# Stage borders of a decoder layer on one core: output products per head in the last attention round, early context loads, the affine of the first mix tiles on VectorE, and the experts' first loads inside the mix

**Trace summary.** The page is one execution under the profiler, slowest core; times in us unless marked ns, Lnnn a source line. Parts: engine busy times, 40 slices in busy tenths (PEclk is TensorE's granted clock), DMA queues, the critical chain, the costliest instruction groups (busy, mean ns, idle before and its releaser), DMA issues. The chain is left out here.

```text
span 2303.4 us, 38297 instructions
## 1 busy us (share of the span) xinstructions
PE 2174.9 (94%) x13202; PEld 1917.7 (83%) x13202; DVE 1385.9 (60%) x2533; ACT 991.9 (43%) x2080; POOL 487.3 (21%) x474
## 2 busy tenths in 40 slices
PE   5999999999999999998687979999999999999998
PEld 4888888887888887887476759999999999999997
DVE  5666665556655566666366745425666666666466
ACT  3444444445444454444362221214666566665111
POOL 1222232223222222232123400740000000000451
PEclk9999999999999999999798989999999999999999
DMA  5233232222322121111433442755888888888675
GB/s 223 98 108 100 95 108 73 73 73 74 110 73 73 58 69 55 64 46 54 126 117 111 155 151 92 288 209 162 292 275 267 283 274 276 271 280 272 222 242 197
DMA packets 194883, 356.43 MB, mean 155 GB/s; under 512 B 9857, under 2 KB 128769, under 8 KB 184961
## 3 DMA queue, kind: packets, MB, share of 16 engines
q1 hardware_dynamic: 184576, 322.01, 43.0%
q0 software_dynamic: 10240, 33.56, 4.2%
HBM read 255.92 MB, written 91.23 MB: 151 GB/s over the span
## 5 line engine op out<-in xcount | busy, mean ns | idle before, releaser
L80 PE MATMUL attn_bank<-weights_w,weights_xt 128*128 128x512 f32 x768 | 310.1, 404 | 14.3 <-DVE attn_qk L675 5.0
L81 PE MATMUL attn_bank<-weights_w,weights_xt 128*128 128x512 f32 x768 | 303.8, 396 | 0.0
L82 PE MATMUL attn_bank<-weights_w,weights_xt 128*128 128x512 f32 x768 | 303.1, 395 | 0.0
L903 POOL TENSOR_TENSOR attn_rms<-attn_sums,all_neg_half 128x4 f32<-128x4 f32 x128 | 135.8, 1061 | 746.7 <-DVE attn_sums L671 746.7
L561 ACT ACTIVATE attn_probs<-attn_bank,attn_neg_max 128x256 f32<-128x256 f32 x256 | 119.3, 471 | 300.4 <-DVE attn_neg_max L694 300.4
L80 PE MATMUL moe_gate<-moe_hT,moe_g_w 128*128 (+1 forms) x736 | 208.6, 283 | 8.2 <-DMA moe_hT<-xt_scratch 8.2
L80 PE MATMUL moe_up<-moe_hT,moe_u_w 128*128 (+1 forms) x736 | 210.1, 286 | 0.7 <-DVE moe_u_w L2384 0.7
L2191 POOL DMA_INDIRECT all_rows<-slot_out,moe_slot x64 | 68.1, 1064 | 668.2 <-DMA slot_out<-moe_y 611.0
L82 PE MATMUL moe_gate<-moe_hT,moe_g_w 128*128 (+1 forms) x736 | 208.6, 283 | 0.0
L81 PE MATMUL moe_gate<-moe_hT,moe_g_w 128*128 (+1 forms) x736 | 208.5, 283 | 0.0
L82 PE MATMUL moe_up<-moe_hT,moe_u_w 128*128 (+1 forms) x736 | 207.6, 282 | 0.0
(11 more groups left out here) (329 smaller groups left out, 5704.8 us busy)
## 6 DMA issues: line engine op xcount, KB each, us to landing
moe_d_raw<-in_w_down SPq DMA_DIRECT2D x48, 768.0 KB, 5.8
moe_g_raw<-in_w_gate SPq DMA_DIRECT2D x48, 704.0 KB, 5.8
moe_u_raw<-in_w_up SPq DMA_DIRECT2D x48, 704.0 KB, 5.6
moe_hT<-xt_scratch SPq DMA_DIRECT2D x32, 1024.0 KB, 5.9
weights_xt<-xt_scratch SPq DMA_DIRECT2D x31, 1024.0 KB, 6.4
slot_rows<-attn_zeros SPq DMA_DIRECT2D x24, 1024.0 KB, 8.6
moe_x_rows<-slot_rows SPq DMA_DIRECT2D x32, 512.0 KB, 5.8
slot_out<-moe_y SPq DMA_DIRECT2D x32, 512.0 KB, 6.5
```

The source lines that it names most:

```text
L80: nc.tensor.matmul(out, a_hi, b_lo, start=start, stop=False)
L81: nc.tensor.matmul(out, a_lo, b_hi, start=False, stop=False)
L82: return nc.tensor.matmul(out, a_hi, b_hi, start=False, stop=stop)
L903: nc.gpsimd.tensor_tensor(rms[:, n, :], sums[:, n, :], neg_half[:, 0:HG], ALU.pow).then_inc(rms_ready, 1)
```

**Timings so far.**

| what | value |
|---|---|
| time, median of 3 runs | 2306.51 us (2306.25 to 2306.58) |
| profiled execution: its time, its span | 2305.17 us, 2303.4 us |
| busy PE / DVE / ACT / POOL | 2174.9 (94%) / 1385.9 (60%) / 991.9 (43%) / 487.3 (21%) us |
| mean granted TensorE clock | 0.982 |
| heads stage begins, mix begins, experts begin | about 1115, 1228 and 1367 us |

**Computes.**

```python
x = x + attn(layernorm(x), wq, wk, wv, wo, q_scale, k_scale)   # 16 heads of 128, rms-normed q and k
x = x + retention(layernorm(x), ctx, ctx, Wh, wg_w, wo_w, gn_gamma, gn_beta)
x = x + moe(layernorm(x))

# attn
q = einsum('bse,ehd->bshd', x, wq); k = ...; v = ...
attn = softmax(einsum('bqhd,bkhd->bhqk', rms(q), rms(k)))
return einsum('bqhd,hde->bqe', einsum('bhqk,bkhd->bqhd', attn, v), wo)

# retention: 4 heads of 128; one Wh for queries, keys and values
Q = einsum('bshd,hde->bshe', xh, Wh); K = ...(ctx); V = K
A = maximum(abs((Q K^T / sqrt(hd) * decay).sum(over the batch)), 1)
O = A V;  Y = (O - mean(O)) / sqrt(var(O) + 1e-3) * gn_gamma + gn_beta
return relu(x @ wg_w) * Y @ wo_w

# moe: router over 16 experts, the best 4 per token, inner width 352, and a shared expert of width 1408
probs = softmax(h @ router_w.T); top 4, renormalised
y = (silu(h @ w_gate[e]) * (h @ w_up[e])) @ w_down[e]
return routed + sigmoid(h @ sh_gate_w) * shared
```

**Patch.**

- Attention, last round: the output product is taken apart per head (`output_part`), each head's six matmuls following other work of the round, in two PSUM banks of their own (`end_bank`); the splitting of the second transposed tile moves behind the fourth head's probabilities and outputs.
- Heads: head weight 0 and its four context quarters are loaded during the last group of attention, into buffers that then exist already (`rows`, `hw_raw`); each quarter has a buffer of its own. The wait for the last layer-norm tiles moves from ahead of the queries to ahead of the last of them.
- Mix: the output weight is loaded at the end of the heads stage. The inverse deviation is computed for the first two tiles and then for the others. The affine of tiles 0 and 1 is done by VectorE in two instructions each, interleaved with the split of the output weight; the wait for that split moves behind the first gate product of round 1. At the end the two last output products go ahead of the layer-norm transposes of tiles 12 and 13, and the last router product is made in two halves.
- Mix to experts: the shared gate weight's three parts and the tokens of batch 0 are loaded during the mix, into buffers that outlive it; the transposes of the logits, their maximum and the exponentials move into the experts' stage, and so does the load of the Silu table, behind them.

```diff
+def early_context(rows, n):
+
+    return rows[:, 4 * n:4 * n + 4, E - P:E]
...
             load_xt((G - 1) * B + 2, 2)
+            sp.wait_ge(w_ready, quarters(G - 1, 0))
+            sp.dma_start(hw_raw[:, :], head_w[0, :, :]).then_inc(contexts_early, 16)
+            for n in range(EC):
+                sp.dma_start(early_context(rows, n), ctxT[0, :, n * 512:(n + 1) * 512].rearrange(
+                    "d (c n) -> d c n", c=4)).then_inc(contexts_early, 16)
...
+            def output_part(i, u):
+
+                pe.wait_ge(oT_ready, HG * i + (u + 1))
+                if u == 0:
+                    pe.wait_ge(w_ready, quarters(G - 1, 0))
+                    pe.wait_ge(v_ready, 2 * i + 2)
+                for tile in range(2):
+                    toks = slice(tile * P, tile * P + P)
+                    cols = slice(u * E, (u + 1) * E)
+                    last = matmul3(nc, end_bank[tile][:, :], oT[:, u, HI, toks], oT[:, u, LO, toks],
+                                   w[:, 3, HI, cols], w[:, 3, LO, cols], u == 0, u == HG - 1)
+                    if u == HG - 1:
+                        last.then_inc(out_done, 1)
+
+            def final_body(i, k):
+                score(i, 0)
+                score(i, 1)
+                flip_probs(i, 0)
+                score(i, 2)
+                weigh(i, 0)
+                flip_probs(i, 1)
+                score(i, 3)
+                output_part(i, 0)
+                weigh(i, 1)
+                turn(i, k, 0)
+                flip_probs(i, 2)
+                output_part(i, 1)
+                weigh(i, 2)
+                turn(i, k, 1)
+                flip_probs(i, 3)
+                output_part(i, 2)
+                weigh(i, 3)
+                output_part(i, 3)
+
             def body(i, b, g, more=True, refill=None, last=False, ln=None):
                 j = i + 1
...
+                if not more:
+                    final_body(i, k)
+                    return
...
+                pT_high(i, 3)
+                if ln == "second" and more:
                     turned_high(k, 1)
-                pT_high(i, 3)
                 oT_high(i, 3)
+                if ln == "second" and not more:
+                    turned_high(k, 1)
...
-                if ln == "second":
-                    turned_low(k, 1)
                 if ln == "all":
                     moments_of(i)
                 pT_low(i, 3)
+                if ln == "second" and more:
+                    turned_low(k, 1)
                 oT_low(i, 3)
+                if ln == "second" and not more:
+                    turned_low(k, 1)
                 split_some(g, refill, 7)
                 if more:
...
                 def load_ctx(h, n):
-                    if NB * h + n >= 2:
-                        sp.wait_ge(ctx_ready, NB * h + (n - 1))
-                    sp.dma_start(ctx_raw[n % 2], ctxT[bass.ds(h, 1), :, quarter(n)].rearrange(
-                        "h d (c n) -> (h d) c n", c=4)).then_inc(ctx_loaded[n % 2], 16)
+                    sp.wait_ge(ctx_ready, NB * (h - 1) + n + 1)
+                    sp.dma_start(ctx_raw[n], ctxT[bass.ds(h, 1), :, quarter(n)].rearrange(
...
-                load_hw(0)
-                load_ctx(0, 0)
-                load_ctx(0, 1)
                 sp.wait_ge(kept[0], kept[1])
                 load_turned(0, chunk_in[0])
-                load_ctx(0, 2)
-                load_ctx(0, 3)
...
+                sp.wait_ge(gw_ready, EC)
+                sp.dma_start(w_raw[:, :, :], out_w.rearrange("(c p) n -> p c n", p=P)).then_inc(w_loaded, 16)
...
-                    pe.wait_ge(ln_ready, 2)
                     for n in range(NB):
+                        if n == NB - 1:
+                            pe.wait_ge(ln_ready, 2)
...
-                    act.wait_ge(ctx_loaded[n % 2], 32 * h + 16 * (n // 2 + 1))
+                    if h == 0:
+                        act.wait_ge(contexts_early, 16 * (NB + 1))
+                    else:
+                        act.wait_ge(ctx_loaded[n], 16 * h)
...
+                    split_head_w(0)
                     moments_from_stats(nc, dve, stats[:, 2 * KEPT:NT, :], ln_mean[:, :], ln_half[:, :], ln_var[:, :],
                                        LN_EPS, ln_step, 0, ln_var_ready)
-                    split_head_w(0)
...
+                        if h == 0 and n == 1:
+                            pool.wait_ge(ln_var_ready, 1)
+                            nc.gpsimd.tensor_tensor(ln_rstd[:, :], ln_var[:, :], neg_half[:, 0:2],
+                                                    ALU.pow).then_inc(ln_rstd_ready, 1)
...
-                sp.dma_start(w_raw[:, :, :], out_w.rearrange("(c p) n -> p c n", p=P)).then_inc(w_loaded, 16)
...
+                sp.wait_ge(w_ready, EC)
+                for it in range(3):
+                    sp.dma_start(raw[:, :, it * P:(it + 1) * P], sh_gate[0, :, :, it * P:(it + 1) * P]).then_inc(
+                        early["gate"][it], 16)
                 with sp.Fori(3, NT // 2) as m:
                     for k in range(2):
                         tile_in(2 * m + k, k)
                     store_parts(m - 3)
+                sp.wait_ge(parts_stored, 32 * (NT // 2 - 3))
+                sp.wait_ge(gated, NT)
+                flat = wide[:, :, :, :].bitcast(F32).rearrange("p l c n -> p (l c n)")
+                sp.dma_start(flat[:, 0:2 * EC * TS], xt_dram[0, :, :, :, :].rearrange("p l c s -> p (l c s)")).then_inc(
+                    early["x"], 16)
...
-                def route_logits(n):
-                    pe.wait_ge(ln_ready, 4 * n + 4)
-                    cols = slice(n * 512, (n + 1) * 512)
+                def route_logits(n, first=0, to=512):
+                    pe.wait_ge(ln_ready, 4 * n + -(-to // P))
+                    cols = slice(n * 512 + first, n * 512 + to)
                     for c in range(EC):
-                        last = matmul3(nc, logit_bank[n][0:W, :], rw[:, HI, c, :], rw[:, LO, c, :], xT[:, HI, c, cols],
-                                       xT[:, LO, c, cols], c == 0, c == EC - 1)
-                    last.then_inc(logit_done, 1)
+                        last = matmul3(nc, logit_bank[n][0:W, first:to], rw[:, HI, c, :], rw[:, LO, c, :],
+                                       xT[:, HI, c, cols], xT[:, LO, c, cols], c == 0, c == EC - 1)
+                    if to == 512:
...
-                pe.wait_ge(w_ready, EC)
                 round_(1, False)
                 round_(2, True)
                 with pe.Fori(3, NT // 2) as m:
                     round_(m, True)
-                ln_flip(NT - 4, 0)
                 flip(NT - 1, 1)
                 out(NT - 2, 0)
+                out(NT - 1, 1)
+                ln_flip(NT - 4, 0)
                 ln_flip(NT - 3, 1)
-                out(NT - 1, 1)
                 pe.wait_ge(rw_ready, 1)
                 for n in range(NB - 1):
                     route_logits(n)
                 ln_flip(NT - 2, 0)
                 ln_flip(NT - 1, 1)
-                route_logits(NB - 1)
-                pe.wait_ge(logit_copied, NB)
-                pe.wait_ge(added, NT)
-                for t in range(NT):
-                    last = nc.tensor.transpose(out_bank[0][:, t * W:(t + 1) * W], logitsT[:, t * P:(t + 1) * P],
-                                               ident[0:W, 0:W])
-                last.then_inc(logit_flipped, 1)
+                route_logits(NB - 1, 0, 2 * P)
+                route_logits(NB - 1, 2 * P, 4 * P)
...
-                act.wait_ge(logits_step, 3)
-                nc.scalar.activation(exp_logits[:, :, :], exp_logits[:, :, :], ACT.Exp).then_inc(exp_done, 1)
-                nc.scalar.activation(exp_gate[:, :], logits[:, :, XP], ACT.Exp, scale=-1.0).then_inc(exp_done, 1)
-                act.wait_ge(exp_done, 2)
+                act.wait_ge(logit_copied, NB)
...
+                def scaled(t, k):
+                    nc.vector.scalar_tensor_tensor(y[:, k, :], o[:, t, :], mean[:, t:t + 1], gamma_b[:, :],
+                                                   ALU.subtract, ALU.mult).then_inc(y_normal, 1)
+
+                def shifted(t, k):
+                    dve.wait_ge(y_normal, t + 1)
+                    nc.vector.scalar_tensor_tensor(y[:, k, :], y[:, k, :], rstd[:, t:t + 1], beta_b[:, :],
+                                                   ALU.mult, ALU.add).then_inc(y_first, 1)
+
+                def out_w_low(c):
+                    dve.wait_ge(w_hi, c + 1)
+                    nc.vector.tensor_tensor(ow[:, LO, c, :], w_raw[:, c, :], ow[:, HI, c, :], ALU.subtract).then_inc(
+                        w_ready, 1)
+
                 def gate_y(t, k):
                     dve.wait_ge(gated, t + 1)
-                    dve.wait_ge(y_ready, t + 1)
+                    if isinstance(t, int) and t < 2:
+                        dve.wait_ge(y_first, t + 1)
+                    else:
+                        dve.wait_ge(y_ready, t - 1)
                     if not isinstance(t, int) or t > 1:
```

(126 more changed lines are left out.)

70 lines of the change are left out of this document (27 added, 43 removed).

**Forecast.** TensorE, busy 94% of the span, was taken to bound the kernel. About 12 us from attention to heads, 4 us from heads to mix and about 9.5 us from mix to experts gave about 25 us: 2281 us, range 2273 to 2291.

**Effect.** The edit saved 1.6% of the run time.

The kernel after took 2268.74 us (median of 4 runs, 2263.03 to 2269.62), the kernel before 2306.38 us (4 runs); the ratio is 0.984, 95% interval 0.9824 to 0.9856.

The account below looks back on a forecast made before the run.

Parts of the forecast that it names:

- The body of the attention rounds is untouched: Attention rounds: savings come at three stage borders only, and the body of the rounds does not change; no gain counted there.
- The clock: All borders: the forecast has no term for a faster TensorE clock; it counts waits, moved matmuls and added delay.
- The end of the mix: Mix to experts: TensorE's 3.8 us wait is covered by output products, saving 2 to 3 us.
- The start of the heads: Attention to heads: 9.1 us wait shrinks to about 3, second of 3.6 mostly goes; 8 us, later waits may take 2.
- The last attention round: Attention's end: 18 output matmuls leave the tail, 4.8 us; low-part wait saves 3 us; interleaving costs some 1.5 us.
- The start of the mix: Heads to mix: the 7.0 us wait for the first gated tile loses GpSimd's affine and most of the weight's split; 4 us.
- The start of the experts: Experts' first products: no 8.2 us token wait; up weight's load and split still begin after the border, but earlier; 7 us.
- The strongest way to the other side: Attention's or mix's queue: a load or wait delays some 8 later rounds by 4 us, about 2315 us; slower 0.03.

**Why the forecast gain was too small.**

The main cause of the gain is that TensorE, which is busy 94% of the span and ends the kernel, waits less at six places that follow one another, and that next to none of it is given back later: from attention's round 25 to the experts' first up product it stood idle 38.6 us instead of 70.8, and was busy 9.5 us less for nearly the same instructions. Put back one at a time, the last attention round cost 7.8 us, the first head's context loads 5.9 us, the experts' first loads 9.5 us and the start of the mix 4.0 us; these 27.2 us, with the 4.6 us of the new order in the rounds and the 5.7 us at the end of the mix, make 37.5 us of the measured 37.6. The last two are read from the traces. The others are differences of medians, each uncertain by some 5 us, so the sum agrees better than it has a right to: taken from each run's ratio to the kernel before beside it, the four are 7.1, 7.6, 11.5 and 4.2 us.

**"The body of the attention rounds is untouched": wrong, 4.7 us.** This is the step that failed in kind; the next one failed in size. The diff moves the split of the second transposed tile behind the fourth head's probabilities not only in the last round but, by the condition `ln == "second" and more`, in all six rounds of the last group that have projections and turn tiles. In each of them TensorE had waited up to 0.9 us for those probabilities. The kernel before with this order alone spends 199.6 instead of 204.2 us in rounds 25 to 30. The forecast priced only the wait of 3.5 us in the last round. With these 4.7 us its sum would have given 2276 us, which still is 7.6 us above the measured 2268.7.

**The clock: a term put at nothing, some 8 us.** The forecast priced waits only. In the last attention round, at the start of the heads and at the start and the end of the mix, TensorE's busy time for nearly the same instructions fell by 1.7, 1.9, 1.5 and 2.6 us, at a granted clock that rose from 0.79, 0.73, 0.74 and 0.97 to 0.83, 0.85, 0.88 and 1.00. These 7.7 us are most of the 8.9 us by which the four places together gave more than forecast. The sums are read from two traces; no run separated them from the waits.

**The end of the mix: mis-sized, forecast 2 to 3 us, measured 5.7.** The forecast took the wait of 3.8 us for the normalised tile, and that some of it would stay. The wait went entirely, and the output product behind it sped up as well. The timeline of TensorE shows it, in the kernel before:

```profile
1341.24 0.78 PE L80 MATMUL mix_out<-mix_ow,mix_wyT 128*128 128x512 f32 x1
1341.81 0.63 PE L81 MATMUL mix_out<-mix_ow,mix_wyT 128*128 128x512 f32 x1
1342.24 0.63 PE L82 MATMUL mix_out<-mix_ow,mix_wyT 128*128 128x512 f32 x1
```

and in the kernel after, for the same product:

```profile
1304.58 0.47 PE L80 MATMUL mix_out<-mix_ow,mix_wyT 128*128 128x512 f32 x1
1304.88 0.40 PE L81 MATMUL mix_out<-mix_ow,mix_wyT 128*128 128x512 f32 x1
1305.12 0.40 PE L82 MATMUL mix_out<-mix_ow,mix_wyT 128*128 128x512 f32 x1
```

Behind the wait the matmuls start every 0.43 us, in a stretch (1336 to 1344 us) with a granted clock of 0.65, a mix of 1.2 and 2.4 GHz; without the wait they start every 0.23 us, at a granted clock of 1.00 (2.4 GHz). The twelve matmuls of that product took 4.85 us from the first's start to the last's end before, and 3.0 us after. So the 3.8 us of wait and these 1.85 us together are about the 5.7 us. No run undid this part alone; the number is from the two traces. Every kernel measured without this part of the change took 101.2 to 101.4 us from the first output product of the mix to the router, and every one with it 95.1 to 97.3 us, also with the start of the mix put back (95.1 us).

**The start of the heads: mechanism right, forecast 6 us, measured 8.4.** With the contexts loaded late again, the first keys waited 9.0 us again and the stretch to the first score was 6.7 us longer. The 2 us that the forecast took off for the later loads of the tokens did happen in kind (waits for the queries rose from 3.8 to 4.6 us in all) but less than forecast, and the matmuls ran faster: the same 51 matmul instructions were busy for 14.99 us before, at a granted clock of 0.73, and for 13.10 us after, at 0.85.

**The last attention round: mechanism right, forecast 6.3 us, measured 7.6** (24.7 to 17.1 us; 25.8 us with this round put back). The forecast took 4.8 us for 18 output products that leave the end, 3 us for the wait, and 1.5 us off for the work added between the heads. That work cost 1.3 us: from the first head's transposes to the fourth's the round took 11.9 us instead of 10.6. Behind the fourth head's transposes 8.8 us were saved (14.1 to 5.2 us), not 7.8. The 24 output products had taken 8.0 us, the first half of them started 0.43 us apart, and the 6 that are left take 1.7 us, started 0.23 us apart; so 6.4 us left the end with the 18, where their busy time in the last part of that stretch, 0.27 us each, had given 4.8.

**The start of the mix: right in kind, forecast 4 us, measured 6.0.** The wait for the first gated tile fell from 7.0 to 0.4 us, and a new wait of 2.1 us for the output weight's split came behind it; the same 44 instructions were busy for 12.78 us at 0.74 before and 11.28 us at 0.88 after, which the forecast did not count.

**The start of the experts: the size right, forecast 7 us, measured 6.9, but by another path.** With the gate weight and tokens loaded late again it is 6.5 us longer, so these loads are the gain. The forecast had the up weight's load still end last, started earlier. In the kernel after it has landed in time (issued at 1327.7 us and landed some 4.3 us later), and the up weight's split on ScalarE starts, at 1333.5 us, behind the exponentials and a table load of 1.28 us; that the two paths give the same number is luck.

**The strongest way to the other side, a load that holds up the queue in the attention or the mix: it did not happen.** Rounds 25 to 30 are as long with the early loads (199.5 us) as with the new order of the split alone and no such loads (199.6), and the mix from its first output product to the router as long with the experts' early loads (95.6 us) as without (95.7).

How the clock and the waits hang together remains partly open. That the faster clock follows from the shorter gaps is what the rows suggest, since it is granted low behind the gaps in both kernels. Some 24 to 32 transposes put into each of three gaps of the kernel before saved no time (ratio 1.0009), though they filled about half of each gap and brought the clock to 1.00 behind two of them. At the experts' start all 36 gate products then took 5.3 us instead of 7.3, and the first up product came no earlier, because it waits for the split of its weight. So a higher clock shortens a stretch only where no other wait ends behind it. No gap was filled with matmuls, and none from end to end. Inside the heads, 2.3 us of the difference between the two profiles are at a clock of 1.00 instead of 0.98, with no cause shown.

**What to carry to other kernels.**

When a diff moves a line inside a loop's body, look at its condition and multiply by the rounds it runs in: 4.7 us over six rounds was worth as much as a stage border's rearrangement. Where TensorE ends the kernel, a wait removed at a border can be worth its length plus what the matmuls behind it lose to the lower clock (here 3.8 and 1.85 us at the end of the mix); the busy time of the same number of instructions, before and after, tells how much that is. Then look at what the engine waits for next: at the start of the experts, products 2 us faster brought nothing. And cut the traces of several kernels at the same events: unchanged stretches then show how far a difference can be trusted (here 922 to 926 us in the experts), which a single pair of spans hides. Put the granted clock beside each stretch, as a stretch without any change in it can differ by it (81.0 to 85.3 us in the heads, at 1.00 to 0.95).

**What was unexpected of the hardware.**

Transposes alone brought the clock back: with 32 of them, float32 and 128x128, put ahead of the experts' first products, the granted clock went from 0.50 to 1.00 at 1371 us, after 4.4 us of nothing but transposes, and the products behind a further 1.3 us of idle time ran at 1.00. With 24 of them in the gap at the heads' start it fell to 0.50 while they ran (1116 to 1118 us), was 1.00 again from 1119 us on, and fell once more behind the next wait of 1.4 us. Executions of one kernel differ with the clock even though nothing in it changed: the runs of after took 2263.0 us at a mean granted clock of 0.991, and 2267.95 to 2269.62 us at 0.987 or 0.988.
